# Router exponentials kept in PSUM, and table stores issued earlier on ScalarE, in the first layer of a two-layer block

### What is the reference?

```python
# first layer
c = einsum('bij,bkj->bik', x, weight[adapter_ids])        # one 512 x 512 adapter matrix per sequence
y = einsum('bth,oh->bto', c, W_base) + b_base
z = einsum('bth,erh->bter', c, lora_A[active])
logits = (einsum('bth,eh->bte', c, router_W) + router_b)[..., active]
alpha = softmax(log(domain_prior[active] + EPS) + logits)
x = x + y + einsum('bteo,bte->bto', einsum('bter,eor->bteo', z, lora_B[active]) * 2.0, alpha)

# second layer: q, k, v projections with rmsnorm and rotary position, attention of 32 heads
# (8 key heads) over a paged cache of 512 keys and the 128 new ones, masked by the sequence
# length, output projection, then a Hadamard transform, float8 rounding and a last product
x = x + last(attention(x, rope_tables(cache_seqlens), mask(cache_seqlens)))
```

### What was edited?

The buffer `expl` in SBUF goes. The exponential is written over the sixteen logit columns of `z_bank` in PSUM, and the `alpha` multiply reads it from there; its other operand `times` stays in SBUF. The `stores` function of ScalarE is split: the rotary table and the mask row are now stored by `table_stores`, which is called ahead of the router's exponential in every step but the last two, where it stands after the copies (in step 8) or where it stood (in step 9). The other two stores stay at the end of the step.

```diff
-        expl = sb("expl", [128, NE])
...
+        expl = [z[:, ZCOLS:ZCOLS + NE] for z in z_bank]
...
-                    nc.scalar.activation(expl[:, :], logit[:, :], ACT.Exp, bias=ntop[:, :]).then_inc(ev["expl_out"], 1)
+                    nc.scalar.activation(expl[q], logit[:, :], ACT.Exp, bias=ntop[:, :]).then_inc(ev["expl_out"], 1)
...
-                def stores():
+                def table_stores():
                     if st.has(-2, B):
                         j = st.number(lambda v: v - 2)
                         act.wait_ge(ev["rope_out"], st.past(-2))
                         act.wait_ge(ev["tab_out"], st.past(-2))
                         st.hold()
                         act.dma_start(flat(rope_dram[bass.ds(j, 1)]), rope[p][:, :]).then_inc(s_tab[p], 16)
                         act.dma_start(flat(mask_dram[bass.ds(j, 1)]), mask[p][0:1, :]).then_inc(s_tab[p], 16)
+
+                def stores():
                     if st.has(-3, B):
...
                 if st.fixed and st.value == B + 1:
+                    table_stores()
                     stores()
...
                     nc.scalar.copy(w_hi[:, bass.ds(st.number(lambda v: v * WC), WC)], raw[p][:, :]).then_inc(ev["w_hi_a"], 1)
+                if not (st.fixed and st.value == B + 1):
+                    table_stores()
                 if st.has(-1, B) and not (st.fixed and st.value in (1, B)):
                     router_exp()
...
-                    nc.vector.tensor_tensor(alpha[:, :], expl[:, :], times[:, :], ALU.mult).then_inc(ev["alpha_mul"], 1)
+                    nc.vector.tensor_tensor(alpha[:, :], expl[q], times[:, :], ALU.mult).then_inc(ev["alpha_mul"], 1)
```

### Where does the old version spend its time?

The page is one execution under the profiler, slowest core; times in us unless marked ns, Lnnn a source line. Parts: engine busy times, 40 slices in busy tenths (PEclk is TensorE's granted clock), DMA queues, the critical chain, the costliest instruction groups (busy, mean ns, idle before and its releaser), DMA issues.

```text
span 1249.7 us, 30342 instructions
## 1 busy us (share of the span) xinstructions
PE 1197.8 (96%) x7096; PEld 1049.3 (84%) x7096; DVE 987.6 (79%) x2214; ACT 742.7 (59%) x1994; POOL 951.0 (76%) x1116
## 2 busy tenths in 40 slices
PE   6797899999999999999999999999999999999887
PEld 5695788888888888888888888888888888888765
DVE  5754788888888888888788888888888888788757
ACT  4123566666666666666666666666666666666522
POOL 3657888887888888887888888888888887888425
PEclk9897899999999999999999999999999999999999
DMA  7755454444444444444444444444444444443003
GB/s 297 270 173 197 130 152 122 108 121 124 120 120 116 118 107 115 124 122 120 119 115 109 111 124 123 121 120 116 117 106 118 124 120 121 114 116 84 18 18 101
DMA packets 203641, 155.22 MB, mean 124 GB/s; under 512 B 157145, under 2 KB 157274, under 8 KB 202594
## 3 DMA queue, kind: packets, MB, share of 16 engines
q1 hardware_dynamic: 191952, 130.35, 38.1%
q0 software_dynamic: 8192, 16.79, 5.0%
q10 hardware_dynamic: 3474, 7.81, 1.6%
HBM read 144.35 MB, written 10.51 MB: 124 GB/s over the span
## 4 chain that ended last, share of the span: by engine, by line
PE 83%; DVE 2%; POOL 2%; issue 2%; SPq 1%; ACT 1%; DMA 0%; DVEq 0%; POOLq 0%; ACTq 0%
PE slot L1034 17%; PE ring_pair L1003 11%; PE slot L162 7%; PE slot L160 7%; PE slot L161 7%; PE o_bank L160 6%; PE o_bank L161 6%; PE o_bank L162 6%; PE wo_bank L160 5%; PE wo_bank L162 5%; PE wo_bank L161 5%; PE ring_pair L1077 2%; POOL vraw L186 1%; SPq L175 1%; PE slot L1110 1%
## 5 line engine op out<-in xcount | busy, mean ns | idle before, releaser
L186 POOL DMA_INDIRECT vraw<-in_v_rows,rows x256 | 252.1, 985 | 115.9 <-issue 61.1
L1159 ACT CAST pt_hi<-ring_pair 128x512 fp32r<-128x512 f32 x320 | 187.4, 586 | 191.4 <-PE ring_pair L1003 189.8
L1311 POOL TENSOR_SCALAR prob<-prob,rsum 128x640 f32<-128x640 f32 x256 | 228.5, 912 | 60.5 <-DVE rsum L1437 60.4
L1219 ACT ACTIVATE prob<-score,nbias,rms 128x640 f32<-128x640 f32 x256 | 236.3, 923 | 41.4 <-DVE nbias L1431 41.1
L1359 DVE TENSOR_TENSOR pt_lo<-ring_pair,pt_hi 128x512 fp32r<-128x512 f32 x320 | 218.9, 684 | 43.9 <-ACT pt_hi L1159 43.7
L1427 DVE CUSTOM_DVE_ANT_0 score<-slot,mask 128x640 f32<-128x640 f32 x256 | 208.1, 813 | 2.2 <-PE slot L1034 2.2
L1003 PE MATMUL ring_pair<-ident,prob 128*128 128x128 f32 x1280 | 192.5, 273 | 4.7 <-POOL prob L1311 2.5
L1003 PEld LDWEIGHTS ring_pair<-ident,prob 128*128 128x128 f32 x1280 | 157.4, 141 | 40.6 <-POOL prob L1311 3.1
L160 PE MATMUL slot<-w_hi,x1ts 128*128 (+1 forms) x512 | 178.2, 348 | 0.0
L162 PE MATMUL slot<-w_hi,x1ts 128*128 (+1 forms) x512 | 172.7, 337 | 0.0
L161 PE MATMUL slot<-w_lo,x1ts 128*128 (+1 forms) x512 | 172.5, 337 | 0.0
(11 more groups left out here) (193 smaller groups left out, 2652.9 us busy)
## 6 DMA issues: line engine op xcount, KB each, us to landing
x1ts<-x1t_scratch SPq DMA_DIRECT2D x62, 512.0 KB, 3.7
raw<-in_weights SPq DMA_DIRECT2D x71, 320.0 KB, 5.9
mask<-mask_scratch SPq DMA_DIRECT2D x64, 320.0 KB, 3.4
kraw<-in_k_pages SPq DMA_DIRECT2D x1024, 16.0 KB
rope<-rope_scratch SPq DMA_DIRECT2D x64, 256.0 KB, 3.0
wc<-in_adapter_w SPq DMA_DIRECT2D x8, 1024.0 KB, 7.3
vraw<-in_v_rows,rows POOLq DMA_INDIRECT x256
x1t_scratch<-x1t ACTq DMA_DIRECT2D x5, 512.0 KB, 3.9
```

The lines of the kernel that those rows point to most:

```text
L186: nc.gpsimd.indirect_dma_start(vraw[:, c, :], None, t["v_rows"], bass.IndirectOffsetOnAxis(rows[:, c:c + 1], 0)).then_inc(s_v, 16)
L1159: nc.scalar.copy(pt_hi[u][:, :], ring[kt % 2][:, :]).then_inc(ev[f"pt_hi_out{kt}"], 1)
L1219: nc.scalar.activation(prob[i0][:, h, :], score[h % 2][:, :], ACT.Exp, bias=nbias[:, h:h + 1], scale=rms[i0][:, h:h + 1], accum_out=psum_r ...
L1311: last = nc.gpsimd.tensor_scalar(prob[i0][:, h, :], prob[i0][:, h, :], rsum[:, h:h + 1], 1.0, ALU.mult, ALU.mult)
```

### What were the times without the change?

| What | Value |
|---|---|
| median of 3 runs | 1253.26 us (1252.02 to 1257.17) |
| the profiled execution's own time | 1251.79 us |
| its span in the trace | 1249.7 us |
| busy share of the span: TensorE, VectorE, ScalarE, GpSimd | 96%, 79%, 59%, 76% |
| mean granted TensorE clock (1 is full) | 0.986 |
| first layer | about the first 112 us of the span |
| `alpha` multiply (L774), 8 times | 175 ns least, 176 ns median, 5718 ns most |
| granted clock 59 to 62, 62 to 65, 65 to 68, 68 to 71 us | 0.56, 0.50, 0.80, 1.00 |
| the adapter product (L441) that starts at 37.92 us | 5.37 us for 32 matmuls |
| the one that starts at 48.60 us | 3.81 us for 32 matmuls |

### Did it help?

Run time stayed within half a per cent, down by 0.26%.

The changed kernel took 1251.39 us in the median of 17 runs (1248.97 to 1255.37), the kernel before 1255.11 us in 17 runs (1251.75 to 1258.98). The ratio is 0.9974, with a 95% interval of 0.9962 to 0.9986: faster by 0.26%, some 3.3 us, where 12 had been forecast.

What follows compares the result with a forecast made beforehand. In the first layer TensorE was taken to set the pace, except where it waits for the router. Stalls and slow products gave 10.9 us, the stores about half of 2: about 12 in total, so 1241.5 us, between 1237 and 1248.

Steps and rivals of the forecast that it cites:

- The step that failed: First-layer loop: only the `alpha` multiply has both operands in SBUF; with the exponential in PSUM it keeps 0.18 us in eight steps.
- slow adapter products: First layer, TensorE after two router waits: adapter products at low clock fall to 3.81 us, giving back 1.40 and 1.56 us.
- the slower outcome: Stores make ScalarE wait for GpSimd's table, 1.7 us in six steps; stall moves to another VectorE instruction; 1263 us; slower: 0.04.
- The stalls' worth: First layer, TensorE's path: two stalls give back 2.43 and 5.54 us; with the adapter products, 10.9 us together.
- about 1 us for the stores: End of first layer: earlier stores start the sum of queries and keys some 2 us earlier; about half reaches the second layer.
- The stores did not hold up the exponential: ScalarE, ahead of the router's exponential: the two store issues take 0.65 us, inside its 2 us of idling.

### Why was the prediction wrong?

The exponentials of the first layer's router were moved from SBUF to PSUM, and two stores were issued earlier. The direction was right, the size wasn't: 12 us forecast, 3.3 measured (ratio 0.9974, interval 0.9962 to 0.9986), outside the range.

**The main cause: the stall moved down the same chain of VectorE instructions, to a tensor-scalar within SBUF.** In two of eight steps of the first layer, the multiply by the expert counts had taken 2.61 and 5.72 us instead of 0.18, until a run of GpSimd instructions was over. With the exponentials in PSUM that multiply takes 0.17 to 0.18 us in all steps. The normalising multiply, three instructions on in the same chain, is a tensor-scalar from SBUF to SBUF, and it took 2.01 and 5.11 us, up to the end of the same GpSimd run. TensorE, which stands behind the end of the chain, waited 2.65 and 4.81 us instead of 3.31 and 5.51: only 0.66 and 0.70 us were gained, the time of the instructions between. With the input of that multiply read from PSUM as well, it took 0.23 us, the stall went to the mask row, behind the chain, and the kernel took 1242.0 us (ratio 0.988, 0.9851 to 0.9909).

**The step that failed** is that the multiply by the expert counts was taken for the only instruction of the loop that GpSimd could keep out, because it alone has two operands in SBUF. On that, all 7.97 us of its two stalls, and 2.96 us of slow adapter products behind them (the 32 matmuls that TensorE does next), were counted as gain; the change gave back 0.66 + 0.70 = 1.36 us of waiting, and both products stayed slow (5.37 us each). "Two operands" was too narrow. That the stall might move to another VectorE instruction was named, but only as a part of the slower outcome, together with a ScalarE that waits for GpSimd's table; the sum had nothing for it. It came about without that wait. The trace of the kernel before had a hint, in step 3 beside a busy GpSimd:

```profile
47.55 0.36 DVE L780 TENSOR_SCALAR alpha<-alpha,rtotal 128x16 f32<-128x16 f32 x1
...
48.16 1.24 DVE L792 TENSOR_SCALAR mask_a<-attn,seq_f 128x512 f32<-128x512 f32 x1
```

The normalising multiply otherwise takes 0.23 us and the mask row 0.48, while the sum and the reciprocal ahead of them kept their lengths. The Trainium skill, page "SBUF — State Buffer", section "Who interferes with whom", says that a VectorE instruction contends with GpSimd if it has two SBUF inputs and GpSimd's instruction reads SBUF, or if it runs in a mode that takes the ports the two engines share, that tensor_scalar can enter such a mode and that tensor_reduce on trn2 can't. The rows agree on each: 5.72 us for the multiply with two SBUF inputs, 5.11 for the tensor-scalar, 0.17 for the sum beside it. The page also says that the loser is blocked for the whole instruction of the other. Here it waited longer, 5.11 us, across the low part of the weights, four rotary products and two sums, none over 1.6 us; the measurement decides. Not every tensor-scalar within SBUF was held: the one-column negative of the maximum took 0.15 us in the middle of the same kind of run.

**The stalls' worth was sized nearly right.** The forecast had 7.97 us of stall and 2.96 us of slow adapter products behind it, 10.9 together, and about 1 us for the stores. With the stall off TensorE's path and the stores moved as well, the stretch from step 2 to the second layer went from 85.9 to 75.6 us, 10.3 of the 12.9 us between the medians (1254.91 and 1242.0); 0.86 and 1.73 us of TensorE's waiting stayed. The products are the clock's part: in step 4 of the changed kernel, behind the wait, one took 5.37 us, with a granted clock of 0.50 from 62 to 65 us (the level of 1.2 GHz), and without the wait it took 3.74 at 1.00 (2.4 GHz). Since the change kept both waits, it kept both slow products.

**The earlier stores removed their wait, and the gain of the shorter stalls was lost on the way.** GpSimd no longer waits 6.42 us for the mask store in step 8, and the sum of queries and keys starts 1.9 us earlier (some 2 us had been forecast), now released by VectorE. Before, then after:

```profile
106.70 1.54 POOL L635 TENSOR_TENSOR front<-front 128x640 f32<-128x640 f32 x1
```

```profile
104.83 1.53 POOL L640 TENSOR_TENSOR front<-front 128x640 f32<-128x640 f32 x1 [5.92 <-DVE front L215]
```

But the GpSimd work that moved forward now runs beside the mask row of step 7, which takes 2.99 instead of 0.49 us and delays the next logits (94.18 instead of 93.14 us), the exponential and ScalarE's copy behind it. TensorE transposes `zs` at 93.44 instead of 94.67 us, and then waits 1.57 us for that copy, so that the LoRA output starts at the same time in both kernels. Before, then after:

```profile
91.06 0.49 DVE L792 TENSOR_SCALAR mask_a<-attn,seq_f 128x512 f32<-128x512 f32 x1
...
95.29 1.13 PE L457 MATMUL xt_bank<-lora_b,zst 128*128 128x512 f32 x2 [0.35 <-ACT zst L511]
```

```profile
95.29 1.13 PE L457 MATMUL xt_bank<-lora_b,zst 128*128 128x512 f32 x2 [1.57 <-ACT zst L511]
```

The 1.2 us that the shorter stalls had brought by then were gone, and what reached the second layer is the 1.9 us of the end. By itself each half is small: the exponentials alone took 1250.9 us (ratio 0.9962, interval 0.9946 to 0.9978), the stores alone 1252.4 (0.9985, 0.9962 to 1.0008).

**The stores did not hold up the exponential**, as forecast: in steps 3 to 6 ScalarE idled 2.04 to 2.06 us before it in the kernel before, and 2.05 to 2.06 in the kernel after.

**What stays open.** The traces show 1.9 us in the first layer, the medians 3.3 to 3.7. The interval reaches down to 1.8 us (0.14% of 1255), so the two may agree. But the clock differs as well: the mean granted clock of a whole execution was 0.989 in the median of the 17 of the changed kernel, and 0.984 in the median of 19 of the kernel before. At equal clock the two kernels overlap: at 0.986 the span was 1250.7, 1250.9 and 1252.0 us after, and 1249.8 to 1251.5 before (4 executions). So a part of the 3.3 us may be the clock's. Whether the change itself raises that clock wasn't tried.

### What carries over to other kernels?

When an instruction is kept out by another engine's run, moving its operands frees it alone: look down the chain for the next instruction that can be kept out in the same way (here the stall of 5.72 us came back as one of 5.11), tensor-scalars from SBUF to SBUF included (here those of 16 and 512 columns were held, one of a single column wasn't), and count as gain only the time up to that one. Move all of them up to the point where the waiting engine is released, or give the other engine a gap there. And price an earlier transfer together with what the engine that it releases will then run beside.

### What did the runs show of the hardware that was not expected?

- A [128 x 16] tensor-scalar of 0.23 us waited up to 5.11 us, through seven GpSimd instructions in a row, and a mask row 5.00 us. In other steps the same multiply met the same rotary instructions and took only 0.38 us. With two of GpSimd's four value gathers issued a step earlier, a long stall came up in step 3, where GpSimd then went from a gather into its next work without a gap (3.70 us, against 0.38 in the changed kernel). What decides it in general isn't settled: in steps 3, 5 and 6 of the changed kernel GpSimd's instructions follow one another just as closely after a first gap. The Trainium skill, page "GPSIMD Engine Reference", section "2.1 Instruction dispatch", says that each of GpSimd's cores starts its share of the next instruction without waiting for the others, by which there need be no moment between two instructions at which all are done. No run here shows it.
- The low clock behind a TensorE wait isn't certain. After a wait of 2.6 us the adapter product took 5.37 us in the changed kernel (granted clock 0.66 from 37 to 40 us), 5.05 with the exponentials alone moved (0.54 from 38 to 41), and 3.75, the full rate, in the kernel with the gathers split (1.00 from 38 to 41).
- The exponential took 277 ns writing to PSUM and 308 writing to SBUF.
